# Fetching each expert's token rows through an inverse slot table instead of scattering them

## The diff under test

`xbuf` goes. LN3's rows are stored to DRAM in token order (`xtok`), each batch as soon as it is normalised. For each part, two one-hot tables are multiplied on PE: `slot_hot` (token by slot, on DVE) and `row_of` (token by expert, holding parts of the token's number, on POOL); the sum over all tokens gives, for each expert and slot, the token that sits there. From it DVE makes `gidx` (rows to fetch) and `outrow` (rows to write) for all experts at once. POOL then fetches each expert's 128 rows with one indirect DMA, into eight slots of `etok`; from the ninth expert on a fetch stands in POOL's loop ahead of a result's scatter.

LN3 of batches 0 and 1 moves into the steady attention (statistics on DVE, the normalisation on POOL). In the drain, PE runs the transposes of batches 0 to 2 and their logits spread over the steps, and softplus, scores and choice of part 0 follow inside the drain. The square root of the scores is made by Ln and Exp, and ScalarE's (ACT) table for those is loaded by hand ahead of the attention and ahead of part 1. The shared units 0 to 3 are in a fixed order around the second routing part, all four ahead of the first expert; the weights' computation (`shares`) moves behind the fetch. PE's expert loop is unrolled.

```diff
-XT3_BANK = (2, 5)
+XT3_BANK = (2, 1, 2, 0)
...
+LOGIT_BANK = (1, 0)
+INV_BANK = 1
...
+TS = 8
...
+        slot_hot, row_of, etok = stage(("slot_hot", [P, 2, NC, CAP], BF), ("row_of", [P, 2, NC, 3, NE], BF), ("etok", [P, TS, D], F32))
...
-        xbuf = nc.dram_tensor("xbuf", (NE * CAP, XW), F32, kind="Internal").ap()
+        xtok = nc.dram_tensor("xtok", (T, D), F32, kind="Internal").ap()
...
-            sp.wait_ge(s["pv_mm"], STEPS)
-            sp.wait_ge(s["scattered"], 16 * 2 * NC)
-            def load_tokens(e, slot):
-                if not (isinstance(e, int) and e < SL):
-                    sp.wait_ge(s["a_tr"], e - SL + 1)
-                    sp.wait_ge(s["outrow_made"], e - SL + 1)
-                sp.dma_start(etok[:, slot, :], xbuf[ds(CAP * e, CAP), :]).then_inc(s[f"tok_ld{slot}"], 16)
-
-            for e in range(SL):
-                load_tokens(e, e)
-            with sp.Fori(0, NE // SL - 1) as i:
-                for slot in range(SL):
-                    load_tokens(SL * i + SL + slot, slot)
+            for b in range(B):
+                sp.wait_ge(s["ln3_norm"], CB * (b + 1))
+                sp.dma_start(xtok[S * b:S * b + S, :].rearrange("(c p) d -> p c d", p=P),
+                             xn[:, CB * b:CB * b + CB, :]).then_inc(s["tok_stored"], 16)
...
+                if i in (9, 13):
+                    b = (i - 9) // 4
+                    rsqrt(b, "ln3", mv, veps, rstd, 1e-5)
+                    pool.wait_ge(s["ln3_rstd"], b + 1)
+                    for c in bchunks(b):
+                        pool.tensor_scalar(xn[:, c, 0:D], x[:, c, :], mv[:, c, 0:1], rstd[:, c:c + 1],
+                                           ALU.subtract, ALU.mult).then_inc(s["ln3_norm"], 1)
...
-            for b in range(B):
+            for b in range(2, B):
                 rsqrt(b, "ln3", mv, veps, rstd, 1e-5)
-            pool.wait_ge(s["ln3_norm"], NC - CB)
-            pool.wait_ge(s["dram_zero"], 32)
+            pool.wait_ge(s["iota_ready"], 5)
+            pool.wait_ge(s["s2_mm"], G * STEPS)
             for part, (c0, c1) in enumerate(PARTS):
-                if part == 1:
-                    pool.wait_ge(s["ln3_norm"], NC)
-                pool.wait_ge(s["addr_ready"], part + 1)
-                for c in range(c0, c1):
-                    for k in range(2):
-                        pool.indirect_dma_start(xbuf, bass.IndirectOffsetOnAxis(addru[:, k, c:c + 1], 0), xn[:, c, :],
-                                                None, bounds_check=NE * CAP - 1, oob_is_err=False
-                                                ).then_inc(s["scattered"], 16)
-
+                pool.wait_ge(s["assigned_ready"], part + 1)
+                for k in range(2):
+                    pool.tensor_tensor(row_of[:, k, c0:c1, :, :],
+                                       hot[:, k, c0:c1, :].rearrange("p c (o e) -> p c o e", o=1).to_broadcast([P, c1 - c0, 3, NE]),
+                                       tval[:, k, c0:c1, :].rearrange("p c (j o) -> p c j o", o=1).to_broadcast([P, c1 - c0, 3, NE]),
+                                       ALU.mult).then_inc(s["row_of_made"], 1)
+
+            def gather_tokens(e):
+
+                if e >= TS:
+                    pool.wait_ge(s["a_tr"], e - TS + 1)
+                pool.indirect_dma_start(etok[:, e % TS, :], None, xtok, bass.IndirectOffsetOnAxis(gidx[:, e:e + 1], 0),
+                                        bounds_check=T - 1, oob_is_err=False).then_inc(s[f"tok_ld{e % TS}"], 16)
+
+            pool.wait_ge(s["pv_mm"], STEPS)
+            pool.wait_ge(s["tok_stored"], 16 * B)
+            pool.wait_ge(s["gidx_ready"], 1)
+            for e in range(TS):
+                gather_tokens(e)
+            pool.wait_ge(s["outrow_made"], 1)
+            pool.wait_ge(s["dram_zero"], 16)
             for e in range(NE):
-                pool.wait_ge(s["outrow_made"], e + 1)
+                if e + TS < NE:
+                    gather_tokens(e + TS)
                 pool.wait_ge(s["out_used"], NS + e + 1)
                 pool.indirect_dma_start(ypair, bass.IndirectOffsetOnAxis(outrow[:, e:e + 1], 0), yb[:, e % SL, :], None,
...
-                nc.scalar.activation(lgt["root"][:, c0:c1, :], lgt["q"][:, c0:c1, :], ACT.Sqrt).then_inc(s["root_ready"], 1)
+                nc.scalar.activation(lgt["nabs"][:, c0:c1, :], lgt["q"][:, c0:c1, :], ACT.Ln,
+                                     bias=tiny[:]).then_inc(s["root_ready"], 1)
+                act.wait_ge(s["root_ready"], 2 * part + 1)
+                nc.scalar.activation(lgt["root"][:, c0:c1, :], lgt["nabs"][:, c0:c1, :], ACT.Exp,
+                                     scale=0.5).then_inc(s["root_ready"], 1)
...
+            act.wait_ge(s["ones_ready"], 3)
+            nc.scalar.preload_act_table_set("natural_log_exp_and_others")
             q1_copy(0)
             for n in range(STEPS + LAG + 2):
                 attend(n)
...
                 if n == STEPS + 2:
                     part_exp(0)
-                if n == STEPS + LAG:
                     part_log(0)
-            part_root(0)
+                if n == STEPS + 3:
+                    part_root(0)
...
+            gate_unit(0, 0)
+            gate_unit(1, 1)
+            nc.scalar.preload_act_table_set("natural_log_exp_and_others")
+            act.wait_ge(s["xT3_tr"], B)
+            nc.scalar.copy(xnT[:, :, S * (B - 1):S * B],
+                           bank[XT3_BANK[B - 1]][:].rearrange("p (k t) -> p k t", k=KC)).then_inc(s["xT3_copied"], 1)
+            part_exp(1)
+            part_log(1)
+            part_root(1)
+            gate_unit(2, 0)
+            gate_unit(3, 1)
             for e in range(2):
                 tokens_unit(e, e)
-            for n in range(NS - 1, PEEL):
+            gate_unit(NS, 0)
...
+                    V.tensor_tensor(hotx[:, k, c, :], hot[:, k, c, :], pos, ALU.mult).then_inc(s["pos_used"], 1)
+                dve.wait_ge(s["pos_used"], 2 * part + 2)
                 after(rt(V.tensor_reduce(pk[:, :, c], hotx[:, :, c, :], AX.X, ALU.add)))
+                dve.wait_ge(s["s2_mm"], G * STEPS)
+                dve.wait_ge(s["iota_ready"], 2)
+                for k in range(2):
+                    V.tensor_tensor(slot_hot[:, k, c, :], slots[:].rearrange("p (o q) -> p o q", o=1).to_broadcast([P, c1 - c0, CAP]),
+                                    pk[:, k, c].rearrange("p (c o) -> p c o", o=1).to_broadcast([P, c1 - c0, CAP]),
+                                    ALU.is_equal).then_inc(s["slot_hot_made"], 1)
+
+            def rows_of_slots():
+
+                dve.wait_ge(s["inv_mm"], 1)
+                V.tensor_reduce(gsum[:], bank[INV_BANK][:, 0:2 * NE].rearrange("p (j e) -> p e j", j=2), AX.X,
+                                ALU.add).then_inc(s["gsum_made"], 1)
+                dve.wait_ge(s["gsum_made"], 1)
+                V.tensor_scalar(gidx[:], gsum[:], -1.0, 0.0, ALU.add, ALU.max).then_inc(s["gidx_ready"], 1)
+                V.tensor_scalar(vacant[:], gsum[:], 0.0, NONE, ALU.is_equal, ALU.mult).then_inc(s["gsum_made"], 1)
+                dve.wait_ge(s["gsum_made"], 2)
+                V.scalar_tensor_tensor(vacant[:], bank[INV_BANK][:, 2 * NE:3 * NE], -1.0, vacant[:], ALU.add,
+                                       ALU.add).then_inc(s["gsum_made"], 1)
+                dve.wait_ge(s["gsum_made"], 3)
+                V.tensor_tensor(outrow[:], vacant[:], gsum[:], ALU.add).then_inc(s["outrow_made"], 1)
+
...
+                if n in (LAG + 2 + NKV + 4, LAG + 2 + 2 * NKV + 4):
+                    ln_stats((n - LAG - 2 - NKV) // NKV, "ln3", "x3_ready")
                 if n == STEPS:
-                    early_turns(0)
+                    ln_stats(2, "ln3", "x3_ready")
+                    xT3_copy(0)
+                    xT3_copy(1)
+                    dve.wait_ge(s["ln3_norm"], 2 * CB)
+                    ln_norm(2, "ln3")
+                if n == STEPS + 1:
+                    xT3_copy(2)
                 if n == STEPS + 2:
                     early_logs(0)
-            softplus(0)
+                if n == STEPS + 3:
+                    softplus(0)
+                    score(0)
+                if n == STEPS + LAG:
+                    choose(0)
...
+            ln_stats(B - 1, "ln3", "x3_ready")
+            ln_norm(B - 1, "ln3")
+            place(0)
+            negative_magnitude(1)
+            hidden_unit(0, 0)
+            log_argument(1)
+            hidden_unit(1, 1)
+            softplus(1)
+            turned_unit(0, 0)
+            score(1)
+            choose(1)
+            turned_unit(1, 1)
+            place(1)
+            out_unit(0, 0, None)
+            rows_of_slots()
+            out_unit(1, 1, None)
+            for n in (2, 3):
+                hidden_unit(n, n % 2)
+            for n in (2, 3):
+                turned_unit(n, n % 2)
+            shares(0)
+            shares(1)
+            for n in (2, 3):
+                out_unit(n, n % 2, None)
+            hidden_unit(NS, 0)
...
```

(186 more changed lines are left out.)

44 lines of the change are left out of this document (13 added, 31 removed).

## The computation

```python
x = x + tanh(g_xattn[0]) * L0_xattn(layernorm(x), ctx, ...)
x = x + tanh(g_ffn[0])   * L0_ffn(layernorm(x), ...)
x = x + tanh(g_xattn[1]) * L1_xattn(layernorm(x), ctx, ctx)
x = x + tanh(g_ffn[1])   * L1_ffn(layernorm(x), ...)          # this layernorm is LN3

def L1_ffn(x, ...):                                           # E = 16, K = 2, CAP = 128, I = 176
    logits = xt @ gate_w.T
    scores = sqrt(softplus(logits))
    _, idx = top_k(scores + gate_b, 2)
    w = take_along_axis(scores, idx); w = w / sum(w)
    pos = running count of the token's expert over all pairs before it
    valid = pos < CAP
    buf[e, pos] += token row                                  # (16, 128, 256)
    h = silu(buf @ W1[e].T) * (buf @ W3[e].T)
    out = h @ W2[e].T
    y = sum over k of out[e, pos] * w * valid
    shared = (silu(xt @ Ws1.T) * (xt @ Ws3.T)) @ Ws2.T
    return y + shared
```

## Baseline

| | |
|---|---|
| median of 3 runs | 355.04 us (353.6 to 356.7) |
| the profiled execution's own time | 351.05 us |
| its span | 349.1 us |
| granted TensorE clock, mean share of full speed | 0.929 |
| busy: PE / DVE / ACT / POOL | 302.8 / 235.5 / 167.0 / 114.3 us |
| chain of waits by engine | PE 76%, DVE 10%, issue 5%, POOL 3%, ACT 3%, DMA 2% |

### Profiler output for the unedited kernel

The page is one execution under the profiler, slowest core; times in us unless marked ns, Lnnn a source line. Parts: engine busy times, 40 slices in busy tenths (PEclk is TensorE's granted clock), DMA queues, the critical chain, the costliest instruction groups (busy, mean ns, idle before and its releaser), DMA issues.

```text
span 349.1 us, 5666 instructions
## 1 busy us (share of the span) xinstructions
PE 302.8 (87%) x1874; PEld 208.9 (60%) x1874; DVE 235.5 (67%) x570; ACT 167.0 (48%) x327; POOL 114.3 (33%) x229
## 2 busy tenths in 40 slices
PE   3899999999997979999999999697164799999980
PEld 2557888888886646666666666363141356556540
DVE  4366788889759695787888888725957234445457
ACT  2544373553332257897898887456332022222102
POOL 2527961408100132122522610700167402333313
PEclk9999999999999967999999999989756589999996
DMA  6810560441000089924004000000022322231046
GB/s 182 352 39 3 223 272 11 105 100 33 1 0 2 0 341 408 284 39 99 9 18 91 19 1 2 2 1 2 0 75 92 103 56 82 83 95 40 34 159 223
DMA packets 18920, 32.13 MB, mean 92 GB/s; under 512 B 3885, under 2 KB 14968, under 8 KB 18254
## 3 DMA queue, kind: packets, MB, share of 16 engines
q1 hardware_dynamic: 17278, 27.85, 25.3%
q0 software_dynamic: 1536, 3.68, 2.9%
q10 hardware_dynamic: 80, 0.26, 0.2%
HBM read 18.54 MB, written 9.70 MB: 81 GB/s over the span
## 4 chain that ended last, share of the span: by engine, by line
PE 76%; DVE 10%; issue 5%; POOL 3%; ACT 3%; DMA 2%; SPq 0%; POOLq 0%; DVEq 0%
PE psum L1239 14%; PE psum L1353 9%; PE psum L1338 9%; PE psum L1460 7%; PE psum L1255 7%; PE psum L1324 5%; PE psum L1477 4%; PE psum L1298 4%; POOL xbuf L457 3%; PE psum L1476 3%; PE psum L1170 2%; PE psum L1442 2%; PE psum L1181 2%; PE psum L1193 2%; DVE x L1137 1%
## 5 line engine op out<-in xcount | busy, mean ns | idle before, releaser
L856 DVE TENSOR_REDUCE mx<-psum 128x4 f32<-128x1024 f32 x64 | 77.5, 1220 | 20.5 <-PE psum L1324 19.4
L599 ACT ACTIVATE ex<-psum 128x512 f32<-128x512 f32 x128 | 73.0, 600 | 24.3 <-PE psum L1338 22.6
L1338 PE MATMUL psum<-qT,kband 64*128 64x256 f32 x256 | 54.4, 328 | 1.9 <-ACT ex L599 1.3
L1338 PEld LDWEIGHTS psum<-qT,kband 64*128 64x128 f32 x256 | 36.0, 195 | 19.1 <-issue 10.4
L1324 PE MATMUL psum<-kband,qT 64*128 64x512 f32 x128 | 43.7, 465 | 2.7 <-DVE mx L856 2.0
L1353 PE MATMUL psum<-ex,vpack 128*32 128x256 f32 x512 | 36.0, 401 | 0.7 <-ACT ex L599 0.7
L1255 PE MATMUL psum<-wd,hs 128*128 128x256 f32 x128 | 29.9, 383 | 1.7 <-DVE x L825 1.7
L1239 PE MATMUL psum<-xnT,wg 128*128 128x256 f32 x128 | 30.6, 382 | 0.0
L1239 PE MATMUL psum<-xnT,wu 128*128 128x256 f32 x128 | 30.2, 379 | 0.0
L464 POOL DMA_INDIRECT ypair<-yb,outrow x16 | 15.5, 972 | 43.0 <-DVE yb L1069 43.0
L1049 DVE TENSOR_TENSOR hx<-sgx,psum 128x176 f32<-128x176 f32 x24 | 8.0, 335 | 29.3 <-ACT sgx L655 29.3
(11 more groups left out here) (174 smaller groups left out, 533.7 us busy)
## 6 DMA issues: line engine op xcount, KB each, us to landing
wx<-in_wx SPq DMA_DIRECT2D x1, 8160.0 KB, 26.6
kband<-kT SPq DMA_DIRECT2D x64, 64.0 KB, 2.0
xbuf<-zeros SPq DMA_DIRECT2D x1, 2176.0 KB, 6.6
etok<-xbuf SPq DMA_DIRECT2D x16, 136.0 KB, 2.1
ypair<-zeros SPq DMA_DIRECT2D x1, 2048.0 KB, 11.2
yg<-ypair SPq DMA_DIRECT2D x8, 256.0 KB, 4.4
x<-in_x SPq DMA_DIRECT2D x4, 256.0 KB, 4.2
wg<-in_wg SPq DMA_DIRECT2D x1, 1024.0 KB, 4.9
```

The source lines that it names most:

```text
L599: nc.scalar.activation(ex[:, k % 2, 2 * u + v, :, :], bank[SCORE_BANKS[u]].rearrange("p (c t) -> p c t", c=CB), ACT.Exp, scale=float(HD) * ...
L856: V.tensor_reduce(mx[:, c, hd:hd + G], psum[:, b0:b0 + 2, :].rearrange("p u (v t) -> p (u v) t", v=2), AX.X, ALU.max).then_inc(s["max_done ...
L1338: mm = M.matmul(bank[SCORE_BANKS[u]][:, S * c:S * c + S], kband[rows, b % 2, kv, v, c * P:c * P + P], qT2[rows, kv, :], start=True, stop=True)
```

## Timing with the edit

New time over old: 0.961, so faster.

The changed kernel took 341.42 us (median of 4 runs, 340.42 to 342.39), the kernel before 355.04 us beside it (353.60 to 356.70), 13.6 us more: a ratio of 0.961, 95% interval 0.955 to 0.968. The profiled execution of the changed kernel took 342.39 us, with a span of 340.6 us.

A forecast was written before the change was run, and what follows sets the result against it. The prediction took POOL's token scatter to bound the stretch from attention to first expert, and PE the loop after. Gains of 6 + 1 + 1.5 + 2, about 10.5 us, gave 345 us, range 339 to 351.

The forecast's parts named there:

- 1 + 1.5: Two terms of the sum: about 1 us from LN3 made early, 1.5 us from part 0's choice and two table loads moved.
- POOL's scatter chain bounded the stretch before: Between attention's end and first expert: sixteen scatters, 1.7 us each, must land before the load that releases PE at 278.71 us.
- 6 us for the fetch in place of the scatters: From part 1's choice to the first expert: 4 to 5 us in place of 10.9, 6 us gained.
- 2.6 less 1 to 2 returned: Drain: early LN3 removes most of PE's 2.60 us wait; part 0's choice ahead of the last residual returns 1 to 2.
- 1 to 2 us from part 0's choice and two table loads leaving part 1's path: Second routing part: moving part 0's choice and two table loads out of part 1's path gives 1 to 2 us more.
- Shared units 2 and 3 ahead of the first expert, 2 us: Before the expert loop: units finished while PE waited, gaining up to one unit, 2 us of 2.83.
- POOL keeps up with fetch and scatter: Expert loop: fetch and scatter take POOL near 2.6 of 2.83 us an expert; with eight slots it should just keep up.
- the rival of the forecast: Expert loop: fetches behind waiting scatters, eight turns at 4.1 us, return 10 us; 358 us with norms' cost; slower: chance 0.05.
- The rival's other half: Steady attention: norms on POOL hold the attention's maxima back, costing 3 us more; part of 358 us; slower: chance 0.05.

## Review

### Why the prediction was right in direction and range, and which terms were off

The forecast was 345 us, 339 to 351, by a sum of 10.5 us; the change gave 341.4 us, 13.6 us less than before. Direction and range held; the sum was too small, and its parts were not the right size. In the traces the way from part 1's slots (the reduction on DVE that gives the positions of its tokens) to the first expert gave 3.3 us where 6 were forecast, the rearranged end of the attention and the routing 6.2 us where 1 + 1.5 were forecast, and the stretch behind the first expert 2.6 us where 2 were. The first two errors offset each other, so that the sum came as near as it did by luck.

**The main cause.** The token rows no longer pass through a chain of 16 scatters that POOL runs one after another, and the end of the attention no longer waits for LN3. No single part makes the gain. With the scatters alone put back the kernel took 346.2 us, 4.8 more; LN3 of batches 0 and 1 alone put back in the drain cost 3.8 us, the choice of part 0 alone put back behind the attention 3.7 us, and all three together about 11 us of the 13.6. The three single costs lie closer together than the runs of one kernel spread (up to 5 us), so their order is not shown. The remaining 2 to 3 us belong to what those three leave in place: the order of the shared units, the tables, the square root, the spread transposes and the unrolled loop, which were not separated.

**POOL's scatter chain bounded the stretch before: right, but at 1.28 us a scatter and not 1.7.** The forecast's 1.7 us spread 11.5 us of idle time over the 16 scatters, but 6.98 us of it were one wait ahead of the first scatter of the kernel before:

```profile
254.66 1.24 POOL L457 DMA_INDIRECT xbuf<-xn,addru  x1 [6.98 <-issue]
```

With the scatters back, POOL ran one every 1.28 us until 271.72 us, although part 1's slots were there at 262.45 us, and PE stood idle 6.98 us for the first rows. From the first scatter to the first expert it was 24.0 to 24.1 us in the kernel before, with the scatters alone put back and with three parts put back, although the chain began 35.2, 30.2 and 36.6 us after the last row maximum: so the start of that chain, which part 0's choice sets, was what counted, and part 1's slots did not.

**"6 us for the fetch in place of the scatters": the term was too large.** The forecast gave 4 to 5 us from the choice to the first expert. The changed kernel's first fetch is issued at 266.77 us, 2.8 us after the reduction that gives part 1's slots begins, and lands up to 3.5 us after its issue (median 2.9 us for a fetch), where 2.1 us was assumed from the load. That makes about 270.3 us at the latest, 6.3 us behind the slots. Then PE is still in units 2 and 3, so the first transposes start at 272.83 us, 8.8 us behind the slots; before it was 12.1. The Trainium skill, page "DMA: Bandwidth & Descriptors", section "Anatomy of one DMA — SWDGE (gpsimd) path", has about 2.0 us plus the bytes over 436 GB/s for such a transfer; for the 128 KB of one fetch that is an estimate of 2.3 us by that page, and the trace's 2.8 to 3.5 us is longer, so the measurement decides.

**LN3 early, "2.6 less 1 to 2 returned": both sizes too small.** Part 0's logits come 4.0 us sooner after the last row maximum. Of that, 2.8 us stand ahead of PE's transposes, which no longer wait for LN3; the other 1.2 us come behind them, where the granted clock was 0.66 from 226 to 231 us before and is 1.00 from 225 to 235 us after. The last copy of attention output, ahead of which part 0's choice now stands on DVE, comes 3.4 us later behind those logits, not 1 to 2; with the choice alone put back, that stretch is 2.5 us shorter.

**"1 to 2 us from part 0's choice and two table loads leaving part 1's path": not shown for the choice, wrong for the tables.** From that last copy to part 1's logits the path is 6.1 us shorter, 2.7 us more than the 3.4 us it had been held back. But with the choice alone put back, the trace from the last row maximum to the first expert was as long as in the changed kernel (49.9 us against 49.8), while the runs were 3.7 us longer. From part 1's logits to its slots it takes 8.97 us after, 8.47 us before, although the logarithm and the root of the scores wait for no table there any more (the one load left, for the shared units, starts at 258.12 us, behind the last exponential of the scores) and the choice itself comes 1.6 us sooner behind the logits. DVE's wait of 2.30 us for PE at 263.69 us shows the reason: the matmul that gives positions stands behind units 2 and 3's gates and unit 0's output on PE, which at the lower clock (a granted mean of 0.55 from 255 to 263 us) last until 263.3 us. With the choice alone put back, part 1's logits come later, and that wait is 0.92 us. Two loads of 1.28 us each left ScalarE and a wait for PE took their place. The Trainium skill, page "ScalarE: Activation LUTs", section "Table sets: the hidden batching unit", puts ln and exp into one set; the trace agrees, with no load between them, and it still gained nothing here.

**Shared units 2 and 3 ahead of the first expert, 2 us: right, slightly small.** From the first transposes to the end it is 2.6 us less, which counts everything that changed behind that mark. With the two units behind those transposes the kernel took 347.3 us; in its trace PE waited 4.6 us for the fetch with nothing to do and ran the units afterwards.

**POOL keeps up with fetch and scatter: right with eight slots, not with four.** In the loop a scatter, a fetch and the next scatter start at 281.96, 283.29 and 284.78 us, one turn in 2.82 us, and PE is busy for all of the 30 us from 285 to 315. With four slots the kernel took 370.1 us: the rival of the forecast, a fetch that stands behind a scatter waiting for a result, is real, and depth is what keeps it off the path. The rival's other half, norms on POOL that hold the attention's maxima back, cost 0.3 us between the first and the last row maximum where 3 were feared.

What stays open: the size of the choice's move (3.7 us by the runs, nearly nothing in one trace up to the first expert), and whether the costs of the three parts add; the traces with scatters have LN3 and the choice on one path, through the start of POOL's chain, but the runs spread too far to decide it.

### What to carry to other kernels

Where one in-order engine issues both a fetch and a store for each turn, the fetch inherits the store's wait for results; the buffers must be deep enough that a fetch is issued several turns ahead (with eight slots PE never waited for rows behind the first expert, with four the kernel took 28.7 us more). When transfers are taken off a path, look at what stands next on the consuming engine: work put there in the meantime can fill the wait, as units 2 and 3 do, or eat the gain, as their gates ate that of the table loads. A short wait on TensorE can cost more than its length when the clock falls with it: with LN3 of two batches put back in the drain, PE waited 2.69 us, the granted clock was 0.83 from 225 to 235 us instead of 1.00, and the logits came 3.8 us later.

### What the runs showed of the hardware that was not expected

The same instruction at the same time took a different time in the two traces, first the kernel before, then the changed kernel:

```profile
23.29 1.07 PE L1154 MATMUL psum<-ctxT,wkT 65*64 65x512 f32 x2
```

```profile
23.30 1.97 PE L1186 MATMUL psum<-ctxT,wkT 65*64 65x512 f32 x2
```

PE was busy without a pause in both from 20 to 36 us, and the stages behind kept the delay: the first row maximum came at 115.74 and 118.98 us, 3.24 us apart, in the opposite direction to the result. The durations differ by a factor of 1.84, near that of TensorE's two clock levels (1.2 and 2.4 GHz), but the granted clock reads 1.00 in both traces over that time, so the cause is not shown. The traces of all six experiments are like the second, 1.97 us and a first row maximum at 118.2 to 119.8 us, also the one with three parts put back; the odd one is the single trace of the kernel before. A comparison of two traces of this kernel is therefore taken from a mark behind the start.

The fetch from DRAM into SBUF landed 2.8 to 3.5 us after its issue, the scatter of rows of nearly the same size into DRAM 2.3 to 2.7 us, while both kept POOL busy for about 1.0 us.
